# A cross-attention and routed feed-forward kernel: mask on four row tiles, logits on column tiles, sums by halves, and a third norm folded into its weights

**Trace summary.** The page is one execution under the profiler, slowest core; times in us unless marked ns, Lnnn a source line. Parts: engine busy times, 40 slices in busy tenths (PEclk is TensorE's granted clock), DMA queues, the critical chain, the costliest instruction groups (busy, mean ns, idle before and its releaser), DMA issues.

```text
span 235.2 us, 5850 instructions
## 1 busy us (share of the span) xinstructions
PE 220.3 (94%) x2212; PEld 175.4 (75%) x2212; DVE 193.3 (82%) x392; ACT 134.9 (57%) x246; POOL 81.4 (35%) x115
## 2 busy tenths in 40 slices
PE   8699989999999999999999879999899999995894
PEld 6577767878787677777767679999767677784693
DVE  3699999999899999999968933288457899899694
ACT  2245676555577659586846952378865546432280
POOL 2141134720160505123543400020226859889200
PEclk9999999999999999999999999999999999999799
DMA  7990000000000000000029993010000000000037
GB/s 209 256 323 23 1 0 3 3 1 3 0 3 0 4 0 3 0 1 3 1 63 371 424 419 159 3 47 3 0 3 0 4 1 0 3 0 0 0 119 242
DMA packets 10208, 15.87 MB, mean 67 GB/s; under 512 B 1809, under 2 KB 8645, under 8 KB 9669
## 3 DMA queue, kind: packets, MB, share of 16 engines
q1 hardware_dynamic: 9277, 14.70, 18.0%
q10 hardware_dynamic: 904, 0.80, 1.1%
HBM read 13.40 MB, written 2.10 MB: 66 GB/s over the span
## 4 chain that ended last, share of the span: by engine, by line
PE 73%; DVE 13%; issue 5%; ACT 3%; DMA 3%; POOL 1%; SPq 1%; DVEq 0%; ACTq 0%
PE pW L1401 6%; PE pS L1714 6%; PE pS L1683 6%; PE pS L1376 5%; PE pS L1701 5%; PE pS L1365 4%; PE pS L1343 4%; PE pS L1725 3%; PE pS L1852 3%; PE pW L1415 3%; PE pS L1361 3%; PE pW L1746 3%; DVE arena L867 3%; PE pS L1465 3%; PE pS L1415 3%
## 5 line engine op out<-in xcount | busy, mean ns | idle before, releaser
L531 ACT COPY arena<-pS 128x512 f32<-128x512 f32 (+1 forms) x45 | 23.6, 543 | 14.9 <-PE pS L1376 10.8
L855 DVE BATCH_NORM_STATS2 st<-xres 128x6 f32<-128x256 f32 x64 | 23.9, 415 | 5.6 <-DMA xres<-in_x 4.9
L867 DVE TENSOR_SCALAR arena<-xres,mv,rstd 128x256 f32<-128x256 f32 x64 | 23.8, 416 | 2.1 <-POOL rstd L380 1.4
L378 POOL TENSOR_SCALAR var<-mv 128x2 f32<-128x2 f32 x32 | 7.6, 237 | 52.1 <-DVE mv L858 52.1
L778 ACT COPY arena<-pS 128x512 f32<-128x512 f32 x32 | 17.3, 592 | 13.5 <-PE pS L1714 13.0
L380 POOL TENSOR_TENSOR rstd<-var,mhalf 128x2 f32<-128x2 f32 x32 | 24.0, 749 | 2.7
L903 DVE TENSOR_REDUCE mx<-pS 128x16 f32<-128x1232 f32 x16 | 22.9, 1432 | 0.4 <-PE pS L1365 0.3
L914 DVE TENSOR_TENSOR arena<-pS,mx 128x1232 f32<-128x1232 f32 x16 | 22.8, 1427 | 0.3
L922 DVE TENSOR_REDUCE sm<-arena 128x16 f32<-128x1232 f32 x16 | 22.8, 1429 | 0.1
L557 ACT ACTIVATE arena<-arena 128x1232 f32<-128x1232 f32 x16 | 19.8, 1239 | 4.7 <-DVE arena L914 4.7
L531 ACT COPY arena<-pW 128x512 f32<-128x512 f32 (+1 forms) x27 | 14.5, 537 | 9.1 <-PE pW L1386 3.1
(11 more groups left out here) (133 smaller groups left out, 505.7 us busy)
## 6 DMA issues: line engine op xcount, KB each, us to landing
arena<-in_f SPq DMA_DIRECT2D x8, 512.0 KB, 7.7
arena<-in_f SPq DMA_DIRECT2D x4, 1024.0 KB, 16.0
out<-xres SPq DMA_DIRECT2D x8, 256.0 KB, 2.2
xres<-in_x SPq DMA_DIRECT2D x7, 256.0 KB, 7.8
xres<-in_x SPq DMA_DIRECT2D x2, 128.0 KB, 2.4
sel<-in_WkT ACTq DMA_DIRECT2D x1, 256.0 KB, 3.3
arena<-in_WqT ACTq DMA_DIRECT2D x1, 256.0 KB, 5.7
sel<-in_WvT SPq DMA_DIRECT2D x1, 256.0 KB
```

Source lines behind the costliest of these rows:

```text
L531: a.copy(dst, src(wb[k])).then_inc(work_out[k], 1)
L855: own.did(v.bn_stats(st6[:, n, t, :], xres[:, T + t, :]))
L867: ins = v.tensor_scalar(dst(t), xres[:, T + t, :], mv[:, n, t, 0:1], rstd[:, n, t:t + 1], ALU.subtract, ALU.mult)
```

**Starting point.**

| what | before |
|---|---|
| median of 3 runs (lowest to highest) | 237.78 us (236.18 to 239.08) |
| the profiled execution | 236.99 us |
| its span | 235.2 us |
| TensorE busy | 220.3 us (94%) |
| VectorE busy | 193.3 us (82%) |
| ScalarE busy | 134.9 us (57%) |
| GpSimd busy | 81.4 us (35%) |
| chain that ended last | PE 73%, DVE 13%, issue 5%, ACT 3%, DMA 3%, POOL 1%, SPq 1% |

**Task.**

```python
# x (2, 1024, 256), ctx (2, 77, 256), mask (2, 1024, 77), all float32 but the mask
x = x + _L0_xattn_ref(_layernorm(x), ctx_1024, ctx_1024, mask, Wq, bq, Wk, bk, Wv, bv, Wo, bo, 16)
x = x + _L0_ffn_ref(_layernorm(x), controller, f1, f2, bias)
x = x + _L1_xattn_ref(_layernorm(x), ctx_1024, W, b)
x = x + _L1_ffn_ref(_layernorm(x), weight_int8, weight_scale, bias)

# first: 16 heads of 16, softmax over 77 keys, keys under the mask at -inf
scores = jnp.where(attn_mask[:, None, :, :], -jnp.inf, Q @ K.T * scale)
A = jax.nn.softmax(scores, axis=-1)
# second: groups of 16 rows; each of 64 experts takes its best row of a group
logits = jnp.einsum('...btd,des->...btes', grouped, controller) + tie
perm = (logits == jnp.max(logits, axis=-3, keepdims=True))
# third: a product with the first half of W, and a constant row of the context
part1 = jnp.einsum('bld,ed->ble', x1, W[:, :d1])
# fourth: x rounded to int8 with one scale for the whole tensor, then an int8 product
```

**Change tried.**

- The mask term was 4 products of 77 rows by 308 columns for a tile. It is now 12 products: the keys are cut in three parts of at most 26, the mask lies on four groups of 32 rows, and group j writes the columns of its part in bank j. The mask comes from memory in four copies.
- The routing logits were computed on 128 columns of doubled weights for all 256 rows of a unit. They are now computed on 64 columns twice, each half for its own 128 rows, and the work behind them on VectorE has 128 elements for a partition in place of 256.
- The sums of the softmax: GpSimd adds the two halves of the keys (`fold`), and VectorE sums 39 elements for a head in place of 77.
- The third norm: the mean over the input rows is taken from the weights once (`mean_weights`, `center_weights`), the transposes take the residual itself, and the scale is applied in `add_third`, behind the product. `third_norm` and its tile are gone, and `add_third` is two calls in place of one.
- The gathers from tile 4 on (before, from tile 8 on) use the banks of the scores.
- The orders of the calls on all engines are new, as are those in which banks are handed round.

```diff
 BK = HB * NK
+HK = (NK + 1) // 2
+KEYS = ((0, 26), (26, 52), (52, NK))
+KS = 26
 PAD = 320
 RW = PAD + P // 2
 CH = JR * PAD // P
 TURNS = (range(0, 4), range(4, 7), range(7, 10))
 GT = 16
-LATE = 8
+MASKED = (0, 2, 4, 8, 12)
+LATE = 4
 ES, F = 64, 64
 NG = NB * SQ // GT
...
-        mask_w = early(NB * SQ // 4).bitcast(I32)
-        mask_u = mask_w.bitcast(U8)
+        mask_w = early(len(KEYS) * NB * SQ // 4).bitcast(I32).rearrange("p (m q) -> p m q", m=len(KEYS))
+        mask_u = mask_w.rearrange("p m q -> p (m q)").bitcast(U8).rearrange("p (m q) -> p m q", m=len(KEYS))
...
-            sp.dma_start(mask_w[0:NK, :].rearrange("k (b q) -> k b q", b=NB),
-                         maskT.rearrange("b k q -> k b q")).then_inc(mask_in, 16)
+            sp.dma_start(mask_w[:, :, 0:P], maskT[:, :, 0:P]).then_inc(mask_in, 16)
             sp.dma_start(unit(1), x_u[1]).then_inc(x_in[1], 16)
             sp.dma_start(wv_s, WvT.rearrange(chunks, c=C)).then_inc(v_in, 16)
...
-            for k in range(2, NU):
+            for k in range(2, 5):
+                sp.dma_start(unit(k), x_u[k]).then_inc(x_in[k], 16)
+            sp.dma_start(mask_w[:, :, P:], maskT[:, :, P:]).then_inc(masks_in, 16)
+            for k in range(5, NU):
                 sp.dma_start(unit(k), x_u[k]).then_inc(x_in[k], 16)
...
-            for h in range(2):
-                sp.dma_start(ctrl_s[:, :, h * ES:(h + 1) * ES], ctrl.rearrange(chunks, c=C)).then_inc(rest_in, 16)
+            sp.dma_start(ctrl_s[:, :, :], ctrl.rearrange(chunks, c=C)).then_inc(rest_in, 16)
             sp.dma_start(tie_s[:, :], tie.partition_broadcast(P)).then_inc(rest_in, 16)
...
+            def fold(T):
+
+                pool.wait_ge(exp_ok, T + 1)
+                after(pool, tot_ok, T - 1)
+                p = prob[:, T % 2, :].rearrange("p (j n) -> p j n", j=JR)[:, :, 0:BK].rearrange("p j (h k) -> p j h k", h=HB)
+                half = folded[:, T % 2, :, :].rearrange("p (j h) k -> p j h k", j=JR)
+                g.tensor_copy(half[:, :, :, HK - 1], p[:, :, :, NK - 1]).then_inc(fold_ok, 1)
+                g.tensor_tensor(half[:, :, :, 0:HK - 1], p[:, :, :, 0:HK - 1], p[:, :, :, HK - 1:NK - 1],
+                                ALU.add).then_inc(fold_ok, 1)
+
...
             first_root(2)
             first_root(3)
+            fold(0)
+            cast_weights()
             first_root(4)
+            fold(1)
+            add_bias(0)
...
 
             def add_constants(k):
 
                 pool.wait_ge(cb_ok, 1)
-                pool.wait_ge(xn3_ok, k + 1)
+                pool.wait_ge(st3, k + 1)
+                bank, n = turns["third", k]
+                pool.wait_ge(turn_p[bank], n)
                 b = k // (NU // NB)
                 g.tensor_tensor(unit(k), unit(k), cb[:, b:b + 1, :].to_broadcast([P, 2, D]), ALU.add).then_inc(cadd_ok, 1)
...
 
             def mask_diagonal():
-                act.wait_ge(sm_in, 16)
-                a.activation(neg_b[0:NK, :], rep_s[0:NK, 0:BK], ACT.Copy, scale=-BIG).then_inc(neg_ok, 1)
+                act.wait_ge(a_in, 16)
+                a.activation(heads(neg_b), diag.unsqueeze(1).to_broadcast([P, HB, KS]), ACT.Copy, scale=-BIG).then_inc(neg_ok, 1)
 
             def mask_bits(first, end):
-                act.wait_ge(mask_in, 16)
-                a.copy(mask_s[0:NK, first:end], mask_u[0:NK, first:end]).then_inc(mask_ok, 1)
+                act.wait_ge(mask_in if end <= 4 * P else masks_in, 16)
+                a.copy(mask_s[:, :, first:end], mask_u[:, :, first:end]).then_inc(mask_ok, 1)
 
...
                         k, n = work["pt", T - 2, m]
                         dve.wait_ge(work_p[k], n)
-                v.tensor_tensor(probability(T), heads(pS4[:, :, 0:BK]),
+                    dve.wait_ge(fold_ok, 2 * (T - 1))
+                v.tensor_tensor(probability(T), bank_heads(pS4[:, :, 0:BK]),
                                 by_head(mx[:, T % 2, :]).unsqueeze(3).to_broadcast([P, JR, HB, NK]),
                                 ALU.subtract).then_inc(sub_ok, 1)
 
             def totals(T):
 
-                dve.wait_ge(exp_ok, T + 1)
+                dve.wait_ge(fold_ok, 2 * T + 2)
                 after(dve, rinv_ok, T // 2 - 1)
-                own.did(v.tensor_reduce(by_head(sm[:, T % 4, :]), probability(T), X, ALU.add))
+                v.tensor_reduce(sm[:, T % 4, :], folded[:, T % 2, :, :], X, ALU.add).then_inc(tot_ok, 1)
 
             def invert(u):
 
...
+            def center_weights():
+                k, n = work["w1", 0]
+                dve.wait_ge(work_p[k], n)
+                v.tensor_tensor(w1_s[:, :, :], w1_s[:, :, :], wb[k][:, 0:D].unsqueeze(1).to_broadcast([P, C, D]),
+                                ALU.subtract).then_inc(work_out[k], 1)
+
...
-                v.tensor_tensor(groups(lg[:, u % 2, :]), groups(wb[k][:, 0:Q]),
-                                tie_s[:, :].unsqueeze(1).to_broadcast([P, GU, GT]), ALU.add).then_inc(work_out[k], 1)
+                v.tensor_tensor(groups(lg[:, u % 2, :]), groups(wb[k][:, 0:P]),
+                                tie_s[:, :].unsqueeze(1).to_broadcast([P, GU // 2, GT]), ALU.add).then_inc(work_out[k], 1)
...
             def third_statistics(k):
                 dve.wait_ge(x2_ok, k + 1)
-                after(dve, xn3_ok, k - 1)
+                after(dve, rs3_ok, k - 1)
                 statistics(2 * k, 2, k % 2, st3)
-
-            def third_norm(k):
-                dve.wait_ge(rs3_ok, k + 1)
-                if k >= 2:
-                    b, m = turns["third", k - 2]
-                    dve.wait_ge(turn_p[b], m)
-                normed(2 * k, 2, k % 2, lambda t: xn3[:, k % 2, t, :], xn3_ok)
 
             def add_third(k):
                 dve.wait_ge(cadd_ok, k + 1)
                 dve.wait_ge(p1_p, k + 1)
-                v.tensor_tensor(unit(k), unit(k), pW[k % 2][:, :].rearrange("p (t d) -> p t d", t=2),
-                                ALU.add).then_inc(x3_ok, 1)
+                dve.wait_ge(rs3_ok, k + 1)
+                for t in range(2):
+                    v.scalar_tensor_tensor(unit(k)[:, t, :], pW[k % 2][:, t * D:(t + 1) * D], rstd[:, k % 2, t:t + 1],
+                                           unit(k)[:, t, :], ALU.mult, ALU.add).then_inc(x3_ok, 1)
 
...
                 after(pe, sub_ok, T)
-                for j in range(JR):
-                    mm(pS4[:, j, 0:BK], mask_s[0:NK, T * P:(T + 1) * P], neg_b[0:NK, :], start=True, stop=False, skip_group_check=True)
+                for m, (k, end) in enumerate(KEYS):
+                    for j in range(JR):
+                        rows = slice(32 * j, 32 * j + end - k)
+                        mm(heads(pS4[:, j, 0:BK])[:, :, k:end], mask_s[rows, m, T * P:(T + 1) * P],
+                           heads(neg_b[rows, :])[:, :, 0:end - k], start=(m == 0), stop=False, skip_group_check=True)
 ...
                 after(pe, work_out[k], n - 1)
                 for c in range(C):
-                    ins = mm(wb[k][:, 0:Q], ctrl_s[:, c, :], xn2T[:, u % 2, c, :], start=(c == 0), stop=(c == C - 1))
+                    for h in range(2):
+                        ins = mm(wb[k][h * ES:(h + 1) * ES, 0:P], ctrl_s[:, c, :],
+                                 xn2T[:, u % 2, c, :].rearrange("p (n h t) -> p h n t", h=2, t=GT)[:, h],
+                                 start=(c == 0), stop=(c == C - 1), skip_group_check=True)
+                ins.then_inc(work_p[k], 1)
+
+            def mean_weights():
+
+                k, n = work["w1", 0]
+                pe.wait_ge(fill_ok, 1)
+                pe.wait_ge(rest_in, 16 * N_REST)
+                after(pe, work_out[k], n - 1)
+                for c in range(C):
+                    ins = mm(wb[k][:, 0:D], mean_w, w1_s[:, c, :], start=(c == 0), stop=(c == C - 1))
                 ins.then_inc(work_p[k], 1)
 
...
             def third_turn(u):
                 k, m = turns["third", u]
-                pe.wait_ge(xn3_ok, u + 1)
+                pe.wait_ge(x2_ok, u + 1)
                 after(pe, turn_out[k], m - 1)
                 for c in range(C):
                     for t in range(2):
-                        ins = tp(tb[k][:, (2 * c + t) * P:(2 * c + t + 1) * P], xn3[:, u % 2, t, c * P:(c + 1) * P], ident)
+                        ins = tp(tb[k][:, (2 * c + t) * P:(2 * c + t + 1) * P], unit(u)[:, t, c * P:(c + 1) * P], ident)
                 ins.then_inc(turn_p[k], 1)
 
             def third(k):
 
                 b, m = turns["third", k]
                 pe.wait_ge(turn_out[b], m)
-                after(pe, x3_ok, k - 1)
+                if k == 0:
+                    bank, n = work["w1", 0]
+                    pe.wait_ge(work_out[bank], n)
+                after(pe, x3_ok, 2 * (k - 1))
                 for t in range(2):
                     for c in range(C):
...
     repeatI = np.where((np.arange(NK)[:, None] == row[None, :] % NK) & (row < BK)[None, :], np.float32(1), np.float32(0))
+    by_key = np.transpose(mask_BxSxS2_bk1, (2, 0, 1))
```

(239 more changed lines are left out.)

526 lines of the change are left out of this document (238 added, 288 removed), and 26 rows, old and new, of the table work_order.

**Predicted.** TensorE and VectorE were taken to bound the attention stretch together, then TensorE alone, with VectorE last on the chain. 237.8 - 5.4 (attention stretch) - 4.4 (last stage) = 228.0 us, range 222.5 to 235.0 us.

**After the run.** Run time went down by 3.2%.

| what | before | after |
|---|---|---|
| median (lowest to highest), 4 runs each | 236.98 us (235.94 to 239.08) | 229.51 us (228.11 to 230.89) |
| ratio, 95% interval | | 0.9684 (0.9639 to 0.9728) |
| the profiled execution, its span | 236.99 us, 235.2 us | 230.89 us, 229.1 us |
| TensorE, VectorE busy | 220.3 us, 193.3 us | 213.8 us, 178.4 us |
| ScalarE, GpSimd busy | 134.9 us, 81.4 us | 138.0 us, 104.2 us |

The account below looks back on a forecast made before the run.

Parts of the forecast that it names:

- time falls only if both lose work: Attention stretch: TensorE and VectorE, 98.67 and 96.80 of 100 us busy, bound the kernel together, so both must lose work.
- The mask term: Attention stretch, TensorE: twelve small products take 0.35 us a tile in place of 0.53 us, giving 16 x 0.18 = 2.9 us.
- The logits: Halved routing logits: TensorE gains 8 x 0.42 = 3.4 us from 0.86 us a unit; VectorE gains some 3 us.
- The sums: Softmax sums on VectorE: 1,429 ns over 1,232 elements becomes 0.75 us over 624, so 16 sums give back 11 us.
- the means of the weights: New work for the third norm, counted against the TensorE savings: it adds 0.9 us.
- The last stage: VectorE saves 5.4 us net behind the expert products; as it trails the scatters there, 4.4 us were counted.
- The addition in two calls: Last stage, VectorE: eight split additions cost an estimated 1.3 us more.
- The norms: Last stage, VectorE: 16 norms of 416 ns go, giving 6.7 us.
- The way to the other side: GpSimd's fold is late or slows VectorE: 0.8 us lost in 16 tiles, about 241 us; slower by over 1%: 0.07.

**Why the prediction was right in sum, and where its terms were not.**

The prediction was 228.0 us (222.5 to 235.0); measured were 229.51 us.

**The main cause.** The kernel is faster because TensorE and VectorE, which had bounded the attention stretch together (98.67 and 96.80 us busy of 100), both lost work there. Twelve mask products on four row groups took 8.3 us off TensorE (6.9 us by its busy time ahead of the expert products, against the kernel with the old ones put back), and the halved sums took 10.2 us off VectorE. The expert products start 8.1 us earlier, at 130.12 us in place of 138.21 us. Two runs show it from both sides. With the four old mask products put back, the kernel took 234.80 us and TensorE was busy for 99.77 of 100 us. With the old sums put back, it took 236.53 us, and VectorE was busy for 99.94 of 102 us. The new mask alone in the kernel before gave 3.0 of its 8.3 us. So the step "time falls only if both lose work" was right, in the sense that one part alone pays only until the other engine is full. The new orders of the calls came with both parts, and what they are worth was not measured.

**The mask term was mis-sized.** The prediction took 46 ns for each instruction on a row group as a bound, guessed 0.35 us for the twelve against 0.53 us for the old four, and so 2.9 us in all. From the first of the twelve to the first score product it is 0.15 us, 12.5 ns each. The old four took 0.62 us by the same measure, and with scores that end sooner the whole saving is 8.3 us. The 46 ns came from the scores, in float32 with 154 columns. In the kernel before, four mask products of 308 bfloat16 columns take 0.53 us of the chain, 0.43 ns a column, and eight float32 instructions of 256 columns take 1.73 us, 0.84 ns a column:

```profile
39.44 0.53 PE pS L1361 x4
178.89 1.73 PE pW L1746 x8
```

By these, a float32 instruction of 154 columns has about 2.9 times the work of a bfloat16 product of 104. Three products of 104 columns one behind the other are then an estimated 0.13 us, and if the four groups run side by side this is the time of all twelve; the trace has 0.15 us. That products on different row groups run at the same time is what the Trainium skill says on the page "TensorE: Matmul & The Clock Gate", in "Part 3: Packing small matmuls — row/col tiling"; the trace agrees, with its 0.15 us.

**The logits were over-sized.** On TensorE 3.4 us were forecast; they went from 0.86 to 0.59 us a unit, 2.2 us. On VectorE some 3 us were forecast and 2.1 us came, as two of its three kinds of call got shorter and the comparison did not. The sums gave 10.2 us for the 11 forecast, and the means of the weights cost the 0.9 us that was forecast.

**The last stage was the step that failed.** The prediction let 4.4 us of VectorE's savings through, because VectorE trails the scatters at the end. With the old last stage put back in the changed kernel, this part takes 64.0 us, as in the kernel before, against 63.6 us in the changed kernel: 0.4 us. TensorE has 46.0 us of work in the stage's 49.5 us, before as after, and VectorE had 9.5 us idle. The tail on VectorE did get shorter, but the scatters ahead of it end later: the last one ended 37.0 us after the first turn of the expert rows, and ends 38.6 us after it now. A chain that ends on one engine does not say that the stage is bound by it. VectorE also saved less than counted, 2.8 us and not 5.4. The addition in two calls cost 1.5 us more (7.0 us busy for 5.5), close to the 1.3 us estimated. The norms were over-sized: counted at 416 ns each, sixteen made 6.7 us, but two in a row overlap, and their line gave back 5.7 us. That leaves 4.2 us; what is missing to 2.8 us is overlap of these norms with the calls next to them.

**Two costs were not in the sum.** The folded norm put one call, the centering of the weights, between the last copies of the gathered rows on VectorE, where it waited 1.59 us for its data. With this one call moved behind two copies the expert products start 1.8 us earlier (about 0.35 us of this is the clock) and the kernel takes 226.38 us; at a like clock that is 1.9 us less than the changed kernel. With the whole folded norm and its last stage undone they start 2.5 us earlier. So the third norm inside the weights, in the place where the change put it, costs more than the 0.4 us that it brings. And in the profiled run TensorE's granted clock fell to 0.50, 1.2 of 2.4 GHz, from 128.2 to about 135 us, beginning 1.9 us ahead of the expert products and behind 7.2 us in which TensorE worked 5.2 us; the first product took 16.57 us in place of 14.20 us. By the mean clocks it was in half of the runs, and its 2.4 us are what lies between the runs at 228.1 to 228.5 us and those at 230.6 to 230.9 us. What sets it off is not settled: with the largest gap filled by products whose result is not used, one of six runs still had the low mean clock.

**How the sum came out near all the same.** By the spans of the profiled runs, 8.1 us were gained ahead of the experts (forecast 5.4), 0.4 in the last stage (forecast 4.4), and 2.4 lost to the clock (forecast none): 6.1 us. The medians differ by 7.5 us, as half of the runs are, by their mean clocks, without that loss. That the total is near the forecast is luck: a mask worth almost three times its estimate stood in for a last stage worth a tenth of it.

**The way to the other side** did not come. It had GpSimd's additions slow the peaks and subtractions of VectorE, or come late. These calls are 1,431 and 1,428 ns after, as against 1,432 and 1,427 ns, and the waits ahead of the sums are 0.4 us in all. The Trainium skill says that GpSimd and VectorE share interfaces to SBUF (page "GPSIMD Engine Reference", section "1. Specifications"), with contention where VectorE has two SBUF inputs or a two-port mode. The two kinds of call named read the scores from PSUM, and the trace shows no slowing of them. Other calls do meet GpSimd: once in the kernel before and twice in the kernel with the old sums, a pair of norms from SBUF to SBUF that began during one of GpSimd's additions took 1.26 to 1.51 us in place of 0.73 us and ended 0.46 to 0.48 us after the addition. In the changed kernel no such pair overlaps an addition by more than about 0.2 us, and none is slowed.

**What to carry to other kernels.**

Where two engines are each at about 97% or more in a stretch, price the parts of a change as a pair: a part pays only until the other engine is full. The cheaper mask gave 3.0 us alone, and 5 to 6 us with the shorter sums beside it. Where a stage ends with a tail on one engine, compare the engines' work over the whole stage before counting a saving, since an order that shortens the tail can push the work ahead of it back. And a small preparing call that waits for another engine belongs behind the calls that are ready, not ahead of them: one such call of 0.69 us cost about 1.9 us here.

**What the runs showed of the hardware that was not expected.**

- Twelve bfloat16 products of 26 rows and 104 columns on four row groups took 0.15 us from the start of the first to the start of the next product behind them, 12.5 ns each, though each loads 128 columns of weights of its own. Four products of 77 rows and 308 columns took 0.62 us.
- GpSimd adds 608 elements for a partition in 1,279 ns (two strided views of the same tile), and 512 elements in 1,272 to 1,281 ns in the other additions of this kernel: a fifth more elements for the same time. Why was not tried.
- Halving the elements of a sum on VectorE, 1,232 to 624, took it from 1,429 to 794 ns. An operation with a scale on 256 elements from PSUM takes 477 ns, where one without on 512 takes 684 ns.
- Two norms in a row on VectorE, from SBUF to SBUF, take 0.73 us; begun while GpSimd added 512 elements for a partition they took 1.26 to 1.51 us and ended 0.46 to 0.48 us after the addition. The traces of the eight kernels have five such pairs, and all five are slowed so; no other pair of norms is.
